# Graph network, dense stage: ScalarE writes the second layer's row biases into the node banks; input tables loaded first, on two queues

## The chip, the core and the metric

One of the cores of a Trainium2 chip runs the whole program in one launch. The metric is device time in microseconds (us), the median of several runs. TensorE is PE in the rows, VectorE DVE, ScalarE ACT, GpSimd POOL, SyncE SP. TensorE's clock has two levels, 1.2 and 2.4 GHz; a granted clock of 1.00 is the upper one throughout.

## What is computed

50000 nodes with 256 features each, 12500 edges sorted by destination. Two layers follow one another, each with a residual and a layer norm around it:

```
L0: h  = norm(x) * ln_w + ln_b
    h  = elu(gat_conv(h; W1, 8 heads of 64))        # 256 -> 512
    h2 = gat_conv(h; W2, 1 head of 256)             # 512 -> 256
    x1 = norm(x + h2)
L1: z  = x1 + segment_sum(relu(x1[src] + edge_attr), dst)
    m  = relu(z @ mW1 + mb1) @ mW2 + mb2
    out = norm(x1 + norm(x1 + relu(m)) * gamma + beta)
```

Every node has a loop to itself, and there are far fewer edges than nodes. So the kernel first computes all nodes as if they had no edges (attention then gives a node its own row back), and afterwards repairs the nodes that edges end in.

## The kernel before

`prepare` loads weights, biases and the index tables and folds them on DVE: norms' gains into weights, each float32 weight into a high and a low float32r part, biases into rows. Its loads are 25 `dma_start` on SyncE's queue, counted by one semaphore `w_in`, and behind them 9 loads of the index tables (`rows`, 97 full rows of 128 indices and short ends), counted by `tab_in`. DVE begins with the tables (L379), then waits for all of `w_in` (L402) and goes on with the weights. `row_bias` holds, in one partition the high part and in another the low part, the bias rows of the second GAT layer (kind 0) and of the MLP (kind 1), each twice; a matmul of `ones` with it (L1201) puts a bias row into all 128 partitions of a bank.

`dense` goes over the nodes in 98 groups of 512 (four rows in each of 128 partitions; the last group has 84 partitions). All five engines run the same software pipeline: a list of (lag, stage) pairs for each engine, handed to `each_group`, is the order in which that engine does its stages in every round; a stage with lag 3 works on the group that began three rounds earlier. Nothing reorders it, each engine is in order, and semaphores tie the lists together. In a round PE turns x (`turn_x`), does the four chunks of the first layer (`gat1`), the MLP's two (`mlp_hidden(m)`, `mlp_out(q)`) of an older group, turns x1 and does the second layer (`gat2(q)`). q is the half of a group, two of the four rows: `node_bank[q]` (256 columns for each row) is used in turn by `gat2(q)` and `mlp_out(q)`.

Every product is three matmuls (high x high, high x low, low x high). The high parts are made on ScalarE (`hi_of_x`, `hi_of_x1`, `elu_hi_of`, `hi_of_hidden`), the low parts on DVE (`lo_of_x`, `lo_of_x1`, `lo_of_hidden`) and on GpSimd (`elu_lo_of`). `exp_of(m)` on ScalarE and `elu_of(m)` on DVE make the activation; ScalarE also applies the norms (`norm_x`, `norm_y`, `norm_s`, `norm_ends`), DVE forms y, v and s (`make_y`, `make_v`, `make_s`), and POOL takes the roots (`rstd_of`).

`nodes` (L1200) serves both users of a node bank: first the bias matmul with start=True over all 512 columns, then the products with start=False on top. `gat2(q)` waits for all four low parts of elu and for `v_set[q]` of three groups back, which says that DVE has read the MLP's result from the bank. `hi_of_hidden(m)` on ScalarE waits, beside its operand, for `mlp_ps` of the group before (L1330), since the parts have one buffer.

Behind `dense` stand the edge stages (`gat1_softmax` to `gine`), which read the tables and `row_bias`.

## Time and profile before

| | |
|---|---|
| median of 3 runs | 3573.64 us (3573.59 to 3578.17) |
| profiled execution | 3573.93 us, span 3572.2 us |
| mean granted clock | 0.947 |
| PE busy | 3049.9 us, 85% |
| DVE busy | 2921.3 us, 82% |
| ACT busy | 2273.9 us, 64% |
| POOL busy | 2385.9 us, 67% |

The shares are means over stages with different limits. The span has a preparation of 89 us, the dense stage up to about 2130 us, and the edge stages. A matmul's duration in a row is from its start to the modelled end of its data's way through the array, and neighbours overlap; the distance between starts is what it takes of the engine.

### The profile page before, as it was taken

The page shows a single profiled execution, that of the slowest core. Times are in us where ns is not written, and L with a number is a line of the kernel's source. Part 1 is how long each engine was busy: PE and PEld are TensorE (multiplying, and loading weights), DVE is VectorE, ACT ScalarE, POOL GpSimd, SP SyncE. Part 2 cuts the span into 40 slices and gives each one's busy share as a digit, 9 for nine tenths or more (in the row PEclk, how much of TensorE's full clock was granted, in tenths as well). Part 3 has the DMA queues.
Part 4 walks back from the last instruction along what each step waited for, and adds up shares of the span by engine and source line. Part 5 has one row for each costly group of instructions (what it writes and reads, how often), then busy time and mean ns, then how long its engine had stood idle before and what let it go on. Part 6 is the DMA issues. An engine that isn't in the chain of part 4 may idle for free. (4 is left out here: it accounts for less than half of the span.)

```text
span 3572.2 us, 67543 instructions
## 1 busy us (share of the span) xinstructions
PE 3049.9 (85%) x18733; PEld 2612.4 (73%) x18733; DVE 2921.3 (82%) x5785; ACT 2273.9 (64%) x4514; POOL 2385.9 (67%) x2430
## 2 busy tenths in 40 slices
PE   0799999999999999999999992699999701658996
PEld 0688888888888888888888881588888601327775
DVE  3588888888888888888888886899999755757887
ACT  0677777777777777777777771355656401765554
POOL 0577777777777777777777761366666573767886
PEclk8899999999999999999999996899999955999999
DMA  1333333343333334334333421244344333865443
GB/s 51 113 128 126 136 138 132 128 145 133 125 138 136 132 129 145 132 125 138 135 132 130 144 101 53 72 117 120 119 122 123 95 100 91 274 223 151 147 151 98
DMA packets 292090, 458.18 MB, mean 128 GB/s; under 512 B 34680, under 2 KB 206987, under 8 KB 291800
## 3 DMA queue, kind: packets, MB, share of 16 engines
q1 hardware_dynamic: 259068, 374.80, 32.0%
q0 software_dynamic: 32928, 82.38, 6.9%
q8 instruction: 27, 0.44, 0.1%
q14 instruction: 67, 0.55, 0.1%
HBM read 205.01 MB, written 259.62 MB: 130 GB/s over the span
## 5 line engine op out<-in xcount | busy, mean ns | idle before, releaser
L1389 POOL TENSOR_TENSOR dense_elu_lo<-dense_elu,dense_elu_hi 128x512 fp32r<-128x512 f32 x392 | 519.6, 1334 | 256.7 <-ACT dense_elu_hi L1322 256.5
L1208 PE MATMUL bank<-w_part,dense_elu_lo 128*128 128x256 f32 x1568 | 441.7, 282 | 0.0
L1207 PE MATMUL bank<-w_part,dense_elu_hi 128*128 128x256 f32 x1568 | 441.3, 281 | 0.0
L1206 PE MATMUL bank<-w_part,dense_elu_hi 128*128 128x256 f32 x1568 | 441.2, 281 | 0.0
L1379 POOL TENSOR_TENSOR dense_ve_rstd_shift<-dense_ve_rstd_shift,minus_half 128x4 f32<-128x4 f32 x392 | 399.2, 1018 | 32.7
L1171 PE MATMUL bank<-dense_xt_hi,w1n_part 128*128 128x512 f32 x784 | 319.7, 408 | 5.1 <-DVE dense_xt_lo L1463 4.7
L1172 PE MATMUL bank<-dense_xt_lo,w1n_part 128*128 128x512 f32 x784 | 310.7, 396 | 0.0
L1173 PE MATMUL bank<-dense_xt_hi,w1n_part 128*128 128x512 f32 x784 | 310.2, 396 | 0.0
L1322 ACT ACTIVATE dense_elu_hi<-dense_elu 128x512 fp32r<-128x512 f32 x392 | 246.7, 630 | 94.7 <-DVE dense_elu L1483 94.7
L1207 PEld LDWEIGHTS bank<-w_part,dense_elu_hi 128*128 128x128 f32 x1568 | 296.0, 189 | 8.7
L1208 PEld LDWEIGHTS bank<-w_part,dense_elu_lo 128*128 128x128 f32 x1568 | 297.2, 190 | 0.0
L1206 PEld LDWEIGHTS bank<-w_part,dense_elu_hi 128*128 128x128 f32 x1568 | 296.8, 189 | 0.0
L1483 DVE SCALAR_TENSOR_TENSOR dense_elu<-dense_elu,bank 128x512 f32<-128x512 f32 x392 | 264.7, 675 | 31.5 <-ACT dense_elu L1311 20.4
L1311 ACT ACTIVATE dense_elu<-bank,minus_one 128x512 f32<-128x512 f32 x392 | 254.5, 674 | 9.6 <-PE bank L1173 9.6
L1427 DVE BATCH_NORM_STATS2 dense_sums<-dense_v 128x6 f32<-128x512 f32 x392 | 257.6, 698 | 0.3
L1463 DVE TENSOR_TENSOR dense_xt_lo<-bank,dense_xt_hi 128x512 fp32r<-128x512 f32 x196 | 133.7, 682 | 128.3 <-ACT dense_xt_hi L1275 128.3
L914 POOL TENSOR_TENSOR gat_messages_msg_lo<-gat_messages_msg,gat_messages_msg_hi 128x512 fp32r<-128x512 f32 x98 | 126.4, 1290 | 165.0 <-ACT gat_messages_msg_hi L857 165.0
L1206 PE MATMUL bank<-mw_part,dense_hid_hi 128*128 128x256 f32 x784 | 221.7, 283 | 0.0
L1208 PE MATMUL bank<-mw_part,dense_hid_lo 128*128 128x256 f32 x784 | 221.6, 283 | 0.0
L1207 PE MATMUL bank<-mw_part,dense_hid_hi 128*128 128x256 f32 x784 | 220.4, 281 | 0.0
L1398 POOL TENSOR_TENSOR dense_x1b<-dense_y,beta 128x1024 f32<-128x1024 f32 x98 | 214.8, 2192 | 0.0
L1292 ACT ACTIVATE dense_v<-dense_v,dense_ve_rstd_shift 128x256 f32<-128x256 f32 x392 | 202.9, 596 | 12.7 <-DVE dense_ve_rstd_shift L1434 12.7
(323 smaller groups left out, 10240.2 us busy)
## 6 DMA issues: line engine op xcount, KB each, us to landing
dense_x<-in_x SPq DMA_DIRECT2D x97, 512.0 KB
h_dram<-dense_h SPq DMA_DIRECT2D x97, 512.0 KB, 3.8
x_dram<-dense_y SPq DMA_DIRECT2D x97, 512.0 KB, 3.3
out<-dense_v SPq DMA_DIRECT2D x97, 512.0 KB, 3.1
ht_dram<-dense_ends_t SPq DMA_DIRECT2D x98, 256.0 KB, 2.1
gat_messages_ht<-ht_dram SPq DMA_DIRECT2D x98, 256.0 KB
x_own_dram<-dense_edge_ends SPq DMA_DIRECT2D x98, 128.0 KB, 2.8
ends_dram<-gat_messages_ends SPq DMA_DIRECT2D x98, 128.0 KB, 1.7
```

The costliest lines, as they stand in the source:

```text
L1171: pe.matmul(to, w[0][:, c, ch], chunk(hi[:, c, :, :]), start=(c == 0), stop=False)
L1172: pe.matmul(to, w[0][:, c, ch], chunk(lo[:, c, :, :]), start=False, stop=False)
L1173: last = pe.matmul(to, w[1][:, c, ch], chunk(hi[:, c, :, :]), start=False, stop=(c == KC - 1))
L1206: pe.matmul(part, hi[:, m, 2 * q + r, :], w[0][:, m, 0:D], start=False, stop=False)
L1207: pe.matmul(part, hi[:, m, 2 * q + r, :], w[1][:, m, 0:D], start=False, stop=False)
L1208: last = pe.matmul(part, lo[:, m, 2 * q + r, :], w[0][:, m, 0:D], start=False, stop=(r == 1 and m == chunks - 1))
L1311: act.activation(elu[item.slot(2)][:, m, :, 0:p], bank_cols(h_bank[m % 2], p), ACT.Exp, bias=k.minus_one[:, 0:1])\
L1322: act.activation(elu_hi[item.slot(2)][:, m, :, 0:p], elu[item.slot(2)][:, m, :, 0:p], ACT.Copy)\
L1379: pool.tensor_tensor(rstd[n][s][0:p, :], ve[n][s][0:p, :], k.half[0:p, :], ALU.pow)\
L1389: pool.tensor_tensor(elu_lo[s][:, m, :, 0:p], elu[s][:, m, :, 0:p], elu_hi[s][:, m, :, 0:p].bitcast(F32), ALU.subtract)\
L1427: last = dve.bn_stats(sums[n][s][0:p, q, :], two(t, q, p).rearrange("p r d -> p d r"))
L1483: dve.scalar_tensor_tensor(e, e, 1.0, bank_cols(h_bank[m % 2], p), ALU.min, ALU.max)\
```

## The change

In `dense`, the bias matmul leaves `nodes`. `mlp_out` issues it itself, `gat2` has none. In its place ScalarE has two new stages, `bias_h2(1)` and `bias_h2(0)`, that copy the bias row from SBUF (`bias_rows`, a new float32 tile, read twice over by a broadcast) into `node_bank[q]` and raise `h2_biased[q]`. The waits that `gat2` had on the bank's earlier users move with them; `gat2` waits for `h2_biased[q]`. All products of both users now have start=False on top of what is in the bank. PE runs the bias matmul once for each node bank at the beginning of the stage (`bank_ready`).

```
@@ -1143 @@ def _(pe):
             pe.wait_ge(ones_set[0], 1)
+            for bank in node_bank:
+                last = pe.matmul(bank[:, :], k.ones[:, :], k.row_bias[:, 0, :, :].rearrange("p r d -> p (r d)"),
+                                 start=True, stop=True)
+            last.then_inc(bank_ready[0], 1)
...
-            def nodes(to, q, kind, chunks, hi, lo, w):
-                pe.matmul(to[:, :], k.ones[:, :], k.row_bias[:, kind, :, :].rearrange("p r d -> p (r d)"),
-                          start=True, stop=False)
+            def nodes(to, q, chunks, hi, lo, w):
...
@@ gat2
-                    after(pe, v_set[q], item, -3)
-                    if item.i is None:
-                        after(pe, h2_set[q:q + 1], item, -1)
-                        after(pe, y_set[q:q + 1], item, -1)
-                    nodes(node_bank[q], q, 0, MC, elu_hi[s], elu_lo[s], k.w2_p).then_inc(h2_ps[q].at(item), 1)
+                    after(pe, h2_biased[q], item, 0)
+                    nodes(node_bank[q], q, MC, elu_hi[s], elu_lo[s], k.w2_p).then_inc(h2_ps[q].at(item), 1)
@@ mlp_out
+                    pe.matmul(node_bank[q][:, :], k.ones[:, :], k.row_bias[:, 1, :, :].rearrange("p r d -> p (r d)"),
+                              start=True, stop=False, skip_group_check=True)
@@ def _(act):
+            def bias_rows(q, kind, biased, item):
+                act.activation(bank_rows(node_bank[q], P), k.bias_rows[:, kind:kind + 1, :].broadcast_to([P, 2, D]), ACT.Copy)\
+                    .then_inc(biased[q].at(item), 1)
+            def bias_h2(q):
+                def stage(item, p):
+                    if not item.follows(1):
+                        act.wait_ge(bank_ready[0], 1)
+                    after(act, v_set[q], item, -3)
...
+                    bias_rows(q, 0, h2_biased, item)
@@ each_group(act, ...)
-            each_group(act, (3, norm_y), (0, norm_x), (1, exp_of(0)), (1, exp_of(3)), (4, hi_of_hidden(0)),
-                            (3, hi_of_x1(0)), (3, hi_of_x1(1)), (1, elu_hi_of(1)), (0, norm_ends), (2, copy_h2(1)),
+            each_group(act, (3, norm_y), (0, norm_x), (2, bias_h2(1)), (1, exp_of(0)), (1, exp_of(3)),
+                            (4, hi_of_hidden(0)), (2, bias_h2(0)), (3, hi_of_x1(0)), (3, hi_of_x1(1)),
+                            (1, elu_hi_of(1)), (0, norm_ends), (2, copy_h2(1)), (1, elu_hi_of(0)), (0, copy_ends),
...
```

ScalarE's order in the dense loop, from `norm_x` to `norm_ends`, before (hid_hi is `hi_of_hidden`, zt_hi `hi_of_x1`, edge_ends `norm_ends`; names in brackets are semaphores):

```order
L1292 ACTIVATE dense_xn<-dense_x,dense_ve_rstd_shift 128x256 x3
L1311 ACTIVATE dense_elu<-bank,minus_one 128x512 [waits dense_elu_lo_set0_0,dense_h_ps0_0]
L1311 ACTIVATE dense_elu<-bank,minus_one 128x512 [waits dense_elu_lo_set3_0,dense_h_ps3_0]
L1331 ACTIVATE dense_hid_hi<-bank 128x512 [waits dense_mlp_ps1_0,dense_mlp_ps0_0,dense_hid_ps0_0]
L1284 ACTIVATE dense_zt_hi<-bank 128x512 [waits dense_hid_ps1_0,dense_hid_ps0_0,dense_x1_turned_0] x2
L1322 ACTIVATE dense_elu_hi<-dense_elu 128x512 [waits dense_h2_ps1_0,dense_h2_ps0_0,dense_elu_set1_0]
L1340 ACTIVATE dense_edge_ends<-dense_edge_ends,dense_ends_shift,dense_ends_rstd 128x256 [waits dense_own_out_0,dense_ends_shift_set_0]
```

and now:

```order
L1318 ACTIVATE dense_xn<-dense_x,dense_ve_rstd_shift 128x256 x3
L1273 ACTIVATE bank<-bias_rows 128x512 [waits dense_v_set1_0]
L1337 ACTIVATE dense_elu<-bank,minus_one 128x512 [waits dense_elu_lo_set0_0,dense_h_ps0_0]
L1337 ACTIVATE dense_elu<-bank,minus_one 128x512 [waits dense_elu_lo_set3_0,dense_h_ps3_0]
L1357 ACTIVATE dense_hid_hi<-bank 128x512 [waits dense_mlp_ps1_0,dense_mlp_ps0_0,dense_hid_ps0_0]
L1273 ACTIVATE bank<-bias_rows 128x512 [waits dense_v_set0_0]
L1310 ACTIVATE dense_zt_hi<-bank 128x512 [waits dense_hid_ps1_0,dense_hid_ps0_0,dense_x1_turned_0] x2
L1348 ACTIVATE dense_elu_hi<-dense_elu 128x512 [waits dense_h2_ps1_0,dense_h2_ps0_0,dense_elu_set1_0]
L1366 ACTIVATE dense_edge_ends<-dense_edge_ends,dense_ends_shift,dense_ends_rstd 128x256 [waits dense_own_out_3,dense_ends_shift_set_0]
```

The two writes `bank<-bias_rows` stand between `norm_x` and the exp, and between the hidden part and `hi_of_x1`; all else on ScalarE keeps its place.

DVE's list is changed at two places. Before, from the sums of x to the shift of the edge ends (dense_ends_ve is `ends_variance`, zt_lo `lo_of_x1`, hid_lo `lo_of_hidden`), in the round in which x is the short last group:

```order
L1427 BN_STATS dense_sums<-dense_x 84x6 x2
L1427 BN_STATS dense_sums<-dense_v 128x6 x2
L1544 BN_STATS dense_ends_sums<-dense_edge_ends 128x6
L1483 SCALAR_TENSOR_TENSOR dense_elu<-dense_elu,bank 128x512
L1550 TENSOR_SCALAR dense_ends_ve<-dense_ends_sums 128x2
L1434 SCALAR_TENSOR_TENSOR dense_ve_rstd_shift<-dense_sums,dense_ve_rstd_shift 128x4
L1527 SCALAR_TENSOR_TENSOR dense_v<-dense_v,dense_sums,gamma 128x256 x4
L1473 TENSOR_TENSOR dense_zt_lo<-bank,dense_zt_hi 128x512
L1507 SCALAR_TENSOR_TENSOR dense_hid_lo<-bank,dense_hid_hi 128x512
L1556 SCALAR_TENSOR_TENSOR dense_ends_shift<-dense_ends_sums,dense_ends_rstd 128x2
```

and now, in the same round:

```order
L1454 BN_STATS dense_sums<-dense_x 84x6 x2
L1571 BN_STATS dense_ends_sums<-dense_edge_ends 128x6
L1454 BN_STATS dense_sums<-dense_v 128x6 x2
L1577 TENSOR_SCALAR dense_ends_ve<-dense_ends_sums 128x2
L1510 SCALAR_TENSOR_TENSOR dense_elu<-dense_elu,bank 128x512
L1461 SCALAR_TENSOR_TENSOR dense_ve_rstd_shift<-dense_sums,dense_ve_rstd_shift 128x4
L1554 SCALAR_TENSOR_TENSOR dense_v<-dense_v,dense_sums,gamma 128x256 x4
L1500 TENSOR_TENSOR dense_zt_lo<-bank,dense_zt_hi 128x512
L1583 SCALAR_TENSOR_TENSOR dense_ends_shift<-dense_ends_sums,dense_ends_rstd 128x2
L1534 SCALAR_TENSOR_TENSOR dense_hid_lo<-bank,dense_hid_hi 128x512
```

The sums of the edge ends come ahead of those of v, `ends_variance` comes ahead of elu, and `ends_shift_of` ahead of the hidden low part.

In `prepare` the 25 loads are two lists: 15 (`w_loads`: GAT weights, norm gains, attention vectors) are issued by ScalarE and counted by `w_in`; 10 (`m_loads`: the MLP's and gamma, beta) by SyncE behind the tables, counted by a new `m_in`, for which DVE waits ahead of L418. DVE gets one more copy, into `bias_rows`. SyncE's queue around the tables, before:

```order
L313 DMA prepare_mw1row<-in_L_gnn_W 128x256
L313 DMA prepare_mb2row<-in_L_gnn_b 128x256
L313 DMA prepare_mw1n<-in_L_gnn_b 1x256
L313 DMA mb_col<-in_L_gnn_b 128x2x1
L329 DMA prepare_rows<-in_src 97x128
L329 DMA prepare_rows<-in_src 1x84
```

and now:

```order
L333 DMA prepare_rows<-in_dst 96x128
L333 DMA prepare_rows<-in_dst 1x85
L335 DMA prepare_mb2row<-in_L_gnn_b 128x256
L335 DMA prepare_mw1row<-in_L_gnn_W 128x256
L335 DMA prepare_mw1n<-in_L_gnn_W 128x256
L335 DMA prepare_mw1n<-in_L_gnn_W 127x256
L335 DMA prepare_mw1n<-in_L_gnn_b 1x256
```

The tables lead the queue, and the MLP's loads follow them. The other load of 127 rows, `prepare_w1n`, is now the ninth on ScalarE's queue.

## Rows read from the trace of the kernel before

**Rows 1.** The page, part 2: busy tenths of TensorE in 40 slices

```profile
PE   0799999999999999999999992699999701658996
```

**Rows 2.** Stretches: length; busy us: PE, PEld, DVE, ACT, POOL; PEclk, DMA share, GB/s

```profile
0.00:89.00 89.00, 6.57 (x16) 3.60 (x16) 34.35 (x71) 0.00 (x0) 3.00 (x19) 0.85 0.19 52
...
400.00:1200.00 800.00, 800.00 (x5375) 709.60 (x5374) 693.98 (x1380) 627.02 (x1231) 592.35 (x617) 1.00 0.39 135
```

**Rows 3.** Groups of instructions by line, 400 to 1200 us

```profile
L1322 ACT ACTIVATE dense_elu_hi<-dense_elu 128x512 fp32r<-128x512 f32 x154 | 97.3, 632 | 39.3 <-DVE dense_elu L1483 39.3
...
L1201 PE MATMUL bank<-row_bias,ones 128*128 128x512 f32 x154 | 68.4, 444 | 0.0
...
L1266 ACT ACTIVATE dense_h<-bank 128x512 f32<-128x512 f32 x77 | 45.9, 596 | 29.4 <-DVE dense_y L1497 29.4
```

**Rows 4.** Timeline of PE in one group: start, duration, line

```profile
1001.90 1.04 PE L1150 MATMUL bank<-ident,dense_xn 128*128 128x128 f32 x8
...
1009.85 0.40 PE L1201 MATMUL bank<-row_bias,ones 128*128 128x512 f32 x1
1010.08 0.28 PE L1206 MATMUL bank<-mw_part,dense_hid_hi 128*128 128x256 f32 x1
...
1011.38 0.28 PE L1208 MATMUL bank<-mw_part,dense_hid_lo 128*128 128x256 f32 x1
...
1016.48 0.48 PE L1201 MATMUL bank<-row_bias,ones 128*128 128x512 f32 x1
1016.79 0.28 PE L1206 MATMUL bank<-w_part,dense_elu_hi 128*128 128x256 f32 x1
1016.91 0.28 PE L1207 MATMUL bank<-w_part,dense_elu_hi 128*128 128x256 f32 x1
```

**Rows 5.** Timeline of ScalarE in the same group; idle before in brackets

```profile
1011.74 0.60 ACT L1331 ACTIVATE dense_hid_hi<-bank 128x512 fp32r<-128x512 f32 x1 [0.72 <-issue]
1012.24 2.07 ACT L1292 ACTIVATE dense_y<-dense_y,dense_ve_rstd_shift 128x256 f32<-128x256 f32 x4
1014.21 2.07 ACT L1292 ACTIVATE dense_xn<-dense_x,dense_ve_rstd_shift 128x256 f32<-128x256 f32 x4
1016.18 1.24 ACT L1311 ACTIVATE dense_elu<-bank,minus_one 128x512 f32<-128x512 f32 x2
1017.32 0.58 ACT L1331 ACTIVATE dense_hid_hi<-bank 128x512 fp32r<-128x512 f32 x1
...
1020.80 1.10 ACT L1340 ACTIVATE dense_edge_ends<-dense_edge_ends,dense_ends_shift,dense_ends_rstd 128x256 f32<-128x256 f32 x2 [1.42 <-DVE dense_ends_shift L1556]
```

**Rows 6.** Timeline of DVE in the same group

```profile
1000.53 0.68 DVE L1473 TENSOR_TENSOR dense_zt_lo<-bank,dense_zt_hi 128x512 fp32r<-128x512 f32 x1
...
1007.26 0.69 DVE L1463 TENSOR_TENSOR dense_xt_lo<-bank,dense_xt_hi 128x512 fp32r<-128x512 f32 x1 [1.33 <-ACT dense_xt_hi L1275]
...
1016.88 0.69 DVE L1483 SCALAR_TENSOR_TENSOR dense_elu<-dense_elu,bank 128x512 f32<-128x512 f32 x1
```

**Rows 7.** Timeline of DVE in the preparation

```profile
46.57 0.43 DVE L379 CAST prepare_rows_f<-prepare_rows 98x512 f32<-98x512 int32 x1 [46.57 <-DMA prepare_rows<-in_dst]
...
51.31 0.36 DVE L404 COPY prepare_lnb_cols<-prepare_lnb 128x128 f32<-128x128 f32 x2
...
87.90 0.15 DVE L460 TENSOR_SCALAR att_const<-prepare_prod 128x1 f32<-128x1 f32 x1
```

**Rows 8.** Table by stretches of the preparation (columns as in rows 2)

```profile
16.00:32.00 16.00, 0.00 (x0) 0.00 (x0) 0.00 (x0) 0.00 (x0) 0.00 (x0) 1.00 0.10 32
38.00:46.00 8.00, 0.00 (x0) 0.00 (x0) 0.00 (x0) 0.00 (x0) 0.00 (x0) 1.00 0.10 25
```

**Rows 9.** DMA queues and issues, 0 to 60 us

```profile
q1 hardware_dynamic: 5190, 4.58, 28.5%
...
prepare_w1n<-in_L_gnn_W SPq DMA_DIRECT2D x1, 254.0 KB
...
prepare_rows<-in_dst SPq DMA_DIRECT2D x2, 48.5 KB
```

More of the change, by code:

```diff
@@ L176, in build @@
         k.row_bias = sb("row_bias", [P, 2, 2, D], F32R)
+        k.bias_rows = sb("bias_rows", [P, 2, D])
         k.ones = sb("ones", [P, P], F32R)
@@ new lines, in prepare @@
+        m_loads = [
+            (mb2row[:, :], m_b2.partition_broadcast(P)),
+            (mw1row0[:, :], m_w1[0:1, :].rearrange("a n -> (a n)").partition_broadcast(P)),
+            (mw1n[:, 0, :], m_w1[1:P + 1, :]),
+            (mw1n[0:P - 1, 1, :], m_w1[P + 1:D, :]),
+            (mw1n[P - 1:P, 1, :], row(m_b1)),
+            (k.mw2[:, :, :], m_w2.rearrange("(c p) n -> p c n", p=P)),
+            (k.mw1[:, :, :], m_w1.rearrange("(c p) n -> p c n", p=P)),
+            (k.gamma[:, :], gamma.partition_broadcast(P)),
+            (k.beta[:, :], beta.partition_broadcast(P)),
+            (k.mb1_col[:, :], m_b1.rearrange("(c p) -> p c", p=P)),
+        ]
@@ L315, in _ @@
+            with nc.allow_non_contiguous_dma(reason="columns of biases, last rows"):
                 sp.wait_ge(tab_set[0], 1)
@@ L329, in _ @@
                     sp.dma_start(to, of).then_inc(tab_in[0], 16)
+                for to, of in m_loads:
+                    sp.dma_start(to, of).then_inc(m_in[0], 16)
                 sp.wait_ge(dv[0], 1)
@@ L1016, in dense @@
         h2_out, x1_out, o_out = sem("h2_out", 2), sem("x1_out", 4), sem("o_out", 2)
+        h2_biased, bank_ready = [sem(f"h2_biased{j}") for j in range(2)], sem("bank_ready")
         x1_set, x1b_set, a_set, s_set, o_set = (
@@ L1205, in nodes @@
                         part = to[:, r * D:(r + 1) * D]
[L1206 to L1207 removed]
+                        pe.matmul(part, hi[:, m, 2 * q + r, :], w[0][:, m, 0:D], start=False, stop=False, skip_group_check=True)
+                        pe.matmul(part, hi[:, m, 2 * q + r, :], w[1][:, m, 0:D], start=False, stop=False, skip_group_check=True)
                         last = pe.matmul(part, lo[:, m, 2 * q + r, :], w[0][:, m, 0:D], start=False,
[L1209 removed]
+                                         stop=(r == 1 and m == chunks - 1), skip_group_check=True)
                 return last
@@ L1260, in _ @@
         def _(act):
+            def bias_rows(q, kind, biased, item):
[6 more added lines that the diff above has]
+                    after(act, v_set[q], item, -3)
+                    if item.i is None:
+                        after(act, h2_set[q:q + 1], item, -1)
+                        after(act, y_set[q:q + 1], item, -1)
+                    bias_rows(q, 0, h2_biased, item)
+                return stage
             def copy_h2(q):
@@ L1561, in _ @@
                             (6, make_v(1)), (2, elu_of(1)), (5, lo_of_hidden(1)), (6, make_v(0)), (0, x_sums),
-                            (6, v_sums), (1, ends_sums_of), (2, elu_of(0)), (1, ends_variance), (7, shift_of("s")),
-                            (6, gain), (4, lo_of_x1(0)), (5, lo_of_hidden(0)), (1, ends_shift_of), (2, elu_of(3)),
+                            (1, ends_sums_of), (6, v_sums), (1, ends_variance), (2, elu_of(0)), (7, shift_of("s")),
+                            (6, gain), (4, lo_of_x1(0)), (1, ends_shift_of), (5, lo_of_hidden(0)), (2, elu_of(3)),
                             (0, shift_of("x")))
```

71 lines of the change are left out of this document (30 added, 41 removed).

## The prediction, made before the changed kernel ran

> **What bounds the kernel now.** I read the slices of the page first [rows 1]: TensorE's digit is 9 in every slice from the third to the twenty-fourth, the dense stage, and 0 in the first. The table by stretches makes both sharper [rows 2]: from 400 to 1200 us PE is busy all 800 us at granted clock 1.00, while DVE stands at 87% and ScalarE at 78% (627 us, so it idles 4.5 us of a group). Until 89 us PE does 6.6 us of work and ScalarE none. So there are two places: the dense loop, one group every 20.8 us (the bias matmul L1201 runs 154 times in 800 us, four to a group [rows 3]), and the 89 us of preparation. The stages behind are not edited.
>
> **The dense loop: what leaves PE.** Two of the four bias matmuls of a group go, those of `gat2`. The mean of 444 ns [rows 3] overlaps the neighbours; what one costs is the distance to the next start: 1009.85 to 1010.08, 0.23 us in the flow, and 1016.48 to 1016.79, 0.31 us, right behind the transposes of `turn_x1` [rows 4]. I read the 0.08 us more as a weight load that is not hidden at that place; it falls on whatever comes first there. So 0.23 us per matmul, 0.46 us a group, 45 us over 98 groups, is the most that PE can give back, if it never waits for the replacement.
>
> **What ScalarE gets.** Two ACTIVATEs of 128x512 f32 from SBUF to PSUM. No row of ScalarE here writes PSUM. The nearest rows of the same size are SBUF to SBUF, 632 ns, and PSUM to SBUF, 596 ns [rows 3]; in a run of ScalarE's operations the next starts 0.50 us (1011.74 to 1012.24) to 0.57 us (two exp from 1016.18 to 1017.32) later [rows 5]. I take 0.60 us to the end, near the middle of the two rows, and 0.52 us to the next start: 1.04 us a group, onto an engine that idles 4.5. The work fits; the place decides.
>
> **Place of the first bias write.** At 1011.74 ScalarE starts `hi_of_hidden(1)` after 0.72 us of idle [rows 5]. The row says "issue", but by the code it waits there for the previous group's `mlp_out(0)`, whose last matmul starts at 1011.38 and ends at 1011.66 [rows 4]. From there ScalarE runs without a gap: hidden 0.50, `norm_y` 1.97, `norm_x` 1.97, free at 1016.18. `bias_h2(1)` goes in here and ends at 1016.78. A waiter follows a little behind (ScalarE above by 0.08 us; I estimate 0.05 for PE), so 1016.83. Meanwhile PE, from the same 1011.66, is ready at 1016.48. It waits 0.35 us, and all that is behind it in its order too. Its first real matmul then stands at 1016.83 and its second at 1017.03 (0.12 us and the bare 0.08), where before they stood at 1016.79 and 1016.91. For q = 1 a wait takes the place of the matmul, and 0.12 us are lost on top. Both ways start from the same event, 5.17 us long through ScalarE and 4.82 us on PE, so this comes back in every group.
>
> **The second bias write** follows two exp and one hidden part and ends at about 1018.9; PE wants it 24 matmuls after 1016.83, at 1019.8. It is covered with 0.9 us to spare, and its 0.23 us is won. Net 0.23 - 0.12 = 0.11 us a group; 98 groups: **11 us**. Were the write's end at 0.72 us (above all rows of this size) it would be nothing; at 0.50 us, 0.21 us a group, 20 us.
>
> **Who notices what is later on ScalarE.** exp comes 0.52 us later, so DVE's `elu_of(0)`, at 1016.88 now [rows 6], does too; the new DVE order takes the short `ends_variance` ahead of it into the hole, which I count at 0.07 us, and the rest of DVE's round is 0.45 us late. It ends in `lo_of_x1(1)`, for which PE's `turn_x` waits: it ends at 1001.21 and `turn_x` starts at 1001.90 [rows 4, 6]. Of 0.69 us of slack 0.24 remain, less the 0.11 won. This chain does not bind, but it caps the gain at 0.24 us a group, 24 us in all, however short the bias write is. Behind the second write ScalarE is 1.04 us late, which ends in the 1.42 us idle before `norm_ends` [rows 5]. Ahead of that stands the high part of elu chunk 1, and behind it GpSimd's `elu_lo_of(1)` and the rstd of v, then DVE's `make_s`: late too, but DVE has 1.33 us of idle in front of its second L1463 [rows 6] to take it up. The wait for `make_v` three groups back, now on ScalarE, holds nothing: PE, which made it until now, started without idle at 1016.48.
>
> The Trainium skill ("ScalarE: Activation LUTs", Step-by-step: what each stage is for) says that ScalarE reaches PSUM sooner than SBUF; the trace has only reads of PSUM, 596 against 632 ns. By that rule the write would be at the short end and the loop's gain nearer 20 us than 11.
>
> **Preparation.** SyncE issues 25 loads, then 9 for the index tables, and DVE's first instruction waits for the tables until 46.57 us [rows 7]. Its work on them lasts until 51.31; from there, where it first needs weights, it is 36.7 us to the end at 88.05. The change adds one copy of 512 columns, 0.43 us by the first row of the group: 37.1 us. So the stage will end 37.1 us after the later of (weights landed) and (tables landed + 4.7).
> How fast can they land? From 16 to 32 us and from 38 to 46 us the DMA share is 0.10 at 25 to 32 GB/s [rows 8], little over one of 16 engines. The sizes fit: 254 KB of w1n in the one stretch, with the like transfer of mw1n of half the size behind it, and the tables of about 48.5 KB in the other [rows 9], three of them. At 24 GB/s that is 10.6, 5.3 and together about 6 us; the second stretch is 8 us long, so I take 7.5. The rest, 4.05 of 4.58 MB [rows 9], goes over 16 engines at 16 times the rate in some 10.5 us. By the sizes the ScalarE queue has 2.7 MB of it (7.0 us), SyncE's behind the tables 1.4 MB (3.5 us). If the two queues work side by side, the weights are there after their own 17.6 us and some 3 us of start and landing, at 21 us: the stage ends at 58, 30 us earlier. If the narrow transfers of both queues take turns on one engine, all is done at 34 + 3 = 37 us and the weights, some way before the last, at 34: end at 71, **17 us** earlier. If the tables land last, 37 + 4.7: end at 79, 9 us earlier. I take 34 us, because the narrow transfers followed one another in the trace and did not overlap. The MLP's loads are asked for 11 us into DVE's stretch and the `z_bias` row later; both I count as covered, since all transfers end at 37 us.
>
> The Trainium skill ("DMA: Bandwidth & Descriptors", Why a DMA increments its semaphore by 16 and not by 1) puts 127 rows on one engine, always the lowest-numbered of the core's; by that the queues share it and the end is 71, not 58. The share of 0.10 agrees with one engine; which one, no row tells.
>
> **Sum.** The profiled execution took 3573.93 us (span 3572.2, 1.7 around it); the median of the runs is 3573.64. 3573.9 - 11 - 17 = **3546 us**.
>
> **Rivals.**
> Full gain: ScalarE always has the bank ready, 45 us in the loop: 3512. For it: ScalarE idles 4.5 us a group. Against: its way starts at PE's own `mlp_out(0)`, and the `lo_of_x1` chain caps it. Chance 0.10.
> No gain in the loop: the write ends at 0.72 us or more, or the DVE chain and the write bind in turn; preparation stays: 3557, or 3565 if the tables land last. Chance 0.15.
> Slower: ScalarE's 1.04 us go through GpSimd's in-order queue into rstd of v, `make_s`, `make_y(0)` and the sums, and eat the 1.33 us before L1463. It decides when that part of DVE comes more than 1.33 us later than now: what is above reaches `gat1(1)` on PE and stays in every round. At 0.3 us a group that is +29, less 17: 3586. Chance 0.08, and 0.07 that it only eats up the rest (3570).
> My forecast, with its own range 3528 to 3560: 0.60.
>
> **Range.** 3518 to 3566 leaves out the slower rival, its milder form, and much of the full gain, about 2 in 10. A measurement of this kernel tells about 0.2%, 7 us, from no change. Faster by more 0.85, within 0.07, slower 0.08.
>
> **What would show it.** Right: in the dense loop PE idle, about 0.3 us a group, before the first `gat2` matmul of q = 1, released by ScalarE's bias write, and none before q = 0; a period of 20.7 us; bias rows on ScalarE of about 0.6 us; DVE's first instruction well before 46 us and the first dense load at about 72 us. Wrong: no PE idle there, an idle released by DVE, bias rows above 0.7 us, or weights landed at 21 us.

## The result, and the profile after

The changed kernel takes 3564.62 us (3561.32 to 3566.74), the kernel before beside it 3575.76 us: ratio 0.9968, 95% interval [0.9958, 0.9979]. So 11 us were won where 28 were forecast (3573.9 less 3546). The profiled execution has a span of 3562.3 us, 9.9 below that of before.

The loop's stretch of the changed kernel, columns as in rows 2:

```profile
400.00:1200.00 800.00, 793.39 (x5304) 693.11 (x5304) 746.27 (x1381) 665.54 (x1305) 583.56 (x612) 1.00 0.38 133
```

TensorE was busy all 800 us [rows 2]; now it idles 6.6 us. ScalarE has 38 us more, about what the 76 writes cost at 0.52 us each, but DVE, which got no work in the loop, has 52 us more. DVE is what to follow. Groups by line of the same stretch (busy us, mean ns | idle before):

```profile
L1564 DVE SCALAR_TENSOR_TENSOR dense_v<-dense_v,dense_ve_rstd_shift,dense_x1b 128x256 f32<-128x256 f32 x156 | 105.8, 741 | 9.8 <-issue 9.8
L1348 ACT ACTIVATE dense_elu_hi<-dense_elu 128x512 fp32r<-128x512 f32 x153 | 96.6, 631 | 55.6 <-DVE dense_elu L1510 55.6
L1292 ACT ACTIVATE dense_h<-bank 128x512 f32<-128x512 f32 x77 | 45.8, 595 | 58.6 <-DVE dense_y L1524 58.6
L1273 ACT ACTIVATE bank<-bias_rows 128x512 f32<-128x512 f32 x76 | 44.8, 589 | 0.0
L1577 DVE TENSOR_SCALAR dense_ends_ve<-dense_ends_sums 128x2 f32<-128x2 f32 x38 | 22.2, 585 | 0.0
```

and of the kernel before:

```profile
L1537 DVE SCALAR_TENSOR_TENSOR dense_v<-dense_v,dense_ve_rstd_shift,dense_x1b 128x256 f32<-128x256 f32 x152 | 63.0, 471 | 0.0
...
L1550 DVE TENSOR_SCALAR dense_ends_ve<-dense_ends_sums 128x2 f32<-128x2 f32 x38 | 6.1, 162 | 0.0
```

The bias write takes 589 ns, as forecast (600). But `make_s` went from 471 to 741 ns and `ends_variance` from 162 to 585, with the same operands and sizes: 43 and 16 us more of DVE; `ends_shift` gave some back (13.7 to 5.8 us).

TensorE of the changed kernel over a group (to set beside rows 4), start, duration, idle before in brackets:

```profile
999.87 1.03 PE L1163 MATMUL bank<-ident,dense_y 128*128 128x128 f32 x8
...
1013.38 0.50 PE L1184 MATMUL bank<-dense_xt_hi,w1n_part 128*128 128x512 f32 x1
...
1013.95 0.39 PE L1186 MATMUL bank<-dense_xt_hi,w1n_part 128*128 128x512 f32 x1
1014.18 0.40 PE L1184 MATMUL bank<-dense_xt_hi,w1n_part 128*128 128x512 f32 x1
...
1014.65 0.40 PE L1186 MATMUL bank<-dense_xt_hi,w1n_part 128*128 128x512 f32 x1
...
1020.74 1.04 PE L1163 MATMUL bank<-ident,dense_y 128*128 128x128 f32 x8
...
1021.95 0.36 PE L1218 MATMUL bank<-w_part,dense_elu_hi 128*128 128x256 f32 x1 [0.17 <-ACT bank L1273]
```

One period is 20.87 us here (999.87 to 1020.74, the starts of `turn_x1`). On the mean of the groups between 400 and 1200 us it is 20.86, before it was 20.83, and the forecast was 20.71. The matmul at 1021.95 waits for the bias write, as forecast: it starts 1.21 us behind `turn_x1`, where the bias matmul started 0.79 us behind it (1.14 were forecast). The profile counts 0.17 us of that as idle, since the transposes' modelled end lies later. The matmul at 1013.38, first of `gat1(1)`, is where a second loss sits: from it to its L1186 are 0.57 us, where the next chunk has 0.47. What held it stands in the waits between 400 and 1200 us (us in total, times, longest). PEld, which loads the weights of that matmul, waits for DVE's low part of x:

```profile
PEld bank L1184 <- DVE dense_xt_lo L1490: 9.7, 38, 0.3
...
PE bank L1218 <- ACT bank L1273: 6.6, 38, 0.2
```

ScalarE in the same group, to set beside rows 5:

```profile
1016.78 0.60 ACT L1357 ACTIVATE dense_hid_hi<-bank 128x512 fp32r<-128x512 f32 x1 [0.41 <-issue]
...
1021.22 0.59 ACT L1273 ACTIVATE bank<-bias_rows 128x512 f32<-128x512 f32 x1
1021.74 1.25 ACT L1337 ACTIVATE dense_elu<-bank,minus_one 128x512 f32<-128x512 f32 x2
```

The write stands where it should and the next operation starts 0.52 us later, also as forecast. It ends at 1021.81 and PE starts at 1021.95: the waiter follows by 0.14 us, not by 0.05.

DVE and GpSimd of the changed kernel in that group, to set beside rows 6:

```profile
1007.45 2.71 DVE L1564 SCALAR_TENSOR_TENSOR dense_v<-dense_v,dense_ve_rstd_shift,dense_x1b 128x256 f32<-128x256 f32 x4 [0.25 <-issue]
...
1012.05 1.27 DVE L1490 TENSOR_TENSOR dense_xt_lo<-bank,dense_xt_hi 128x512 fp32r<-128x512 f32 x2
...
1021.70 0.66 DVE L1577 TENSOR_SCALAR dense_ends_ve<-dense_ends_sums 128x2 f32<-128x2 f32 x1
...
1008.42 1.46 POOL L1416 TENSOR_TENSOR dense_elu_lo<-dense_elu,dense_elu_hi 128x512 fp32r<-128x512 f32 x1 [1.07 <-ACT dense_elu_hi L1348]
...
1020.14 2.19 POOL L1425 TENSOR_TENSOR dense_x1b<-dense_y,beta 128x1024 f32<-128x1024 f32 x1
```

`make_s` (the row at 1007.45) takes 2.71 us for its four instructions, while GpSimd's `elu_lo_of` runs from 1008.42 to 1009.88. `ends_variance` ends at 1022.36, right behind `add_beta` (20.14 + 2.19 = 22.33). In the kernel before the same pairs stood otherwise:

```profile
1001.73 1.66 DVE L1537 SCALAR_TENSOR_TENSOR dense_v<-dense_v,dense_ve_rstd_shift,dense_x1b 128x256 f32<-128x256 f32 x4
...
1020.41 0.36 DVE L1556 SCALAR_TENSOR_TENSOR dense_ends_shift<-dense_ends_sums,dense_ends_rstd 128x2 f32<-128x2 f32 x1
...
1003.13 1.41 POOL L1389 TENSOR_TENSOR dense_elu_lo<-dense_elu,dense_elu_hi 128x512 fp32r<-128x512 f32 x1 [1.84 <-ACT dense_elu_hi L1322]
...
1019.46 1.29 POOL L1389 TENSOR_TENSOR dense_elu_lo<-dense_elu,dense_elu_hi 128x512 fp32r<-128x512 f32 x1 [0.80 <-ACT dense_elu_hi L1322]
```

`elu_lo_of` then started 1.40 us behind the start of `make_s`, which was nearly over; now it starts 0.97 us behind, and the fourth instruction of `make_s` falls into it. One victim was already there in the kernel before: `ends_shift`, 0.36 us, ends at 1020.77, where `elu_lo_of` ends (1020.75).

The durations of the single instructions of `make_s` in the loop, min/median/max ns, first of the changed kernel:

```profile
L1564 DVE SCALAR_TENSOR_TENSOR dense_v<-dense_v,dense_ve_rstd_shift,dense_x1b x156: 476/483/1526, 402.7 to 1196.3; 128x256 f32<-128x256 f32 x156
```

then of the kernel before:

```profile
L1537 DVE SCALAR_TENSOR_TENSOR dense_v<-dense_v,dense_ve_rstd_shift,dense_x1b x152: 468/471/475, 418.6 to 1190.3; 128x256 f32<-128x256 f32 x152
```

The median hardly moved, so it isn't that all run slower. The mean of 741 ns is that of three at 0.48 us and one at 1.52: one of four stands still while GpSimd works.

The preparation, to set beside rows 7 and 8; DVE's timeline:

```profile
27.57 0.43 DVE L385 CAST prepare_rows_f<-prepare_rows 98x512 f32<-98x512 int32 x1 [27.57 <-DMA prepare_rows<-in_dst]
...
35.60 0.36 DVE L410 COPY prepare_lnb_cols<-prepare_lnb 128x128 f32<-128x128 f32 x2 [3.31 <-DMA prepare_att<-in_L_gnn_att_dst]
...
72.04 0.15 DVE L468 TENSOR_SCALAR att_const<-prepare_prod 128x1 f32<-128x1 f32 x1
```

and what all DMA queues moved in its first 40 us, one number for each us:

```profile
GB/s 0 16 244 290 237 242 335 284 159 148 66 24 23 23 24 25 23 24 23 75 149 141 144 23 23 22 18 80 206 146 205 343 358 247 108 34 23 20 3 0
```

The weights are there at 35.6 us (forecast 34), the stage ends at 72.19 in place of 88.05: 15.9 us won, 17 forecast. There are still stretches at 18 to 25 GB/s, 12 us of them ahead of 35.6.

### The profile page after: what moved, and what is told of

It reads as the page before. It is cut to its first block and busy times, and to the rows that moved or that the text cites. A ratio compares the mean times of both kernels' runs of the same rounds, so it can differ in the third digit from the quotient of the medians.

```text
span 3562.3 us, 67360 instructions
## 1 busy us (share of the span) xinstructions
PE 3040.5 (85%) x18539; PEld 2576.3 (72%) x18539; DVE 3048.2 (86%) x5786; ACT 2374.4 (67%) x4710; POOL 2371.2 (67%) x2430
## 5 line engine op out<-in xcount | busy, mean ns | idle before, releaser
L1184 PE MATMUL bank<-dense_xt_hi,w1n_part 128*128 128x512 f32 x784 | 327.8, 418 | 5.1 <-DVE dense_xt_lo L1490 4.7
L1186 PE MATMUL bank<-dense_xt_hi,w1n_part 128*128 128x512 f32 x784 | 310.0, 395 | 0.0
L1564 DVE SCALAR_TENSOR_TENSOR dense_v<-dense_v,dense_ve_rstd_shift,dense_x1b 128x256 f32<-128x256 f32 x392 | 260.3, 727 | 23.8 <-issue 23.7
L1403 POOL TENSOR_SCALAR dense_ve_rstd_shift<-dense_sums 128x4 f32<-128x4 f32 x392 | 77.1, 197 | 297.1 <-DVE dense_sums L1454 274.2
L1292 ACT ACTIVATE dense_h<-bank 128x512 f32<-128x512 f32 x196 | 116.6, 595 | 148.5 <-DVE dense_y L1524 148.5
```

Source lines behind the costliest of these rows:

```text
L1184: pe.matmul(to, w[0][:, c, ch], chunk(hi[:, c, :, :]), start=(c == 0), stop=False)
L1186: last = pe.matmul(to, w[1][:, c, ch], chunk(hi[:, c, :, :]), start=False, stop=(c == KC - 1))
L1564: last = dve.scalar_tensor_tensor(v[s][0:p, r, :], v[s][0:p, r, :], rstd["v"][s][0:p, r:r + 1], x1b[s][0:p, r, :], ALU.mult, ALU.add)
```

## The experiments

No run leaves anything out of what is computed; the edits change order or the cutting of loads only. E1 and E9 start from the kernel before, all others from the changed one. The period is the mean distance between the starts of `turn_x` one group apart, over the 36 to 39 groups between 400 and 1200 us; E4, E5 and E13 each had one group there that was 0.3 to 1.2 us longer, which is left out. The texts written ahead of the runs use the distance of a single group, up to 0.03 us off this mean.

| | edit | median us | ratio to before [95%] | period |
|---|---|---|---|---|
| changed | | 3564.62 | 0.9968 [0.9958, 0.9979] | 20.86 |
| E1 | before, loads on two queues only | 3557.79 | 0.9954 [0.9937, 0.9970] | 20.82 |
| E3 | bias write ahead of `norm_x` | 3562.39 | 0.9967 [0.9955, 0.9980] | 20.86 |
| E4 | `rstd_of("y")` ahead of `elu_lo_of(0)` | 3559.40 | 0.9957 [0.9943, 0.9971] | 20.78 |
| E5 | E3 and E4 | 3554.39 | 0.9943 [0.9926, 0.9959] | 20.71 |
| E7 | E5, `elu_of(0)` ahead of `ends_variance` | 3547.56 | 0.9923 [0.9906, 0.9939] | 20.68 |
| E8 | narrow loads split | 3545.92 | 0.9922 [0.9905, 0.9938] | 20.86 |
| E9 | E1, narrow loads split | 3545.17 | 0.9917 [0.9900, 0.9933] | 20.82 |
| E10 | E7 and E8 | 3532.76 | 0.9881 [0.9865, 0.9898] | 20.69 |
| E6 | DVE's list as before | 3607.00 | 1.0093 [1.0076, 1.0110] | 21.34 |
| E11 | E7, `norm_x` behind exp | 3602.59 | 1.0081 [1.0064, 1.0098] | 21.28 |
| E12 | E11 and E8 | 3586.33 | 1.0033 [1.0020, 1.0045] | 21.28 |
| E13 | E10, `norm_y` ahead of `hi_of_hidden(1)` | 3570.59 | 0.9988 [0.9979, 0.9998] | 21.16 |
| E14 | E13, `ends_shift_of` behind `elu_of(3)` | 3500.25 | 0.9788 [0.9772, 0.9805] | 20.36 |
| E15 | E6, `ends_shift_of` behind `elu_of(3)` | 3564.21 | 0.9965 [0.9951, 0.9979] | 20.86 |

**E1: the loads alone.** The new `prepare` in the kernel before.

```
-            dve.wait_ge(w_in[0], n_w * 16)
+            dve.wait_ge(w_in[0], len(w_loads) * 16)
...
+            dve.wait_ge(m_in[0], len(m_loads) * 16)
             v.tensor_copy(row_b[:, 1, 0:D], mb2row[:, :])
```

> The kernel before with the new preparation alone (two lists of loads on two queues, tables first; no bias write on ScalarE, dense stage as before). If the whole gain of the change is the preparation's and the dense loop loses (both theories): DVE's stretch of the preparation ends about 72 us instead of 88, the dense period stays at 20.82 us, and the time is about 15.5 us below before, that is 4 to 6 us below the changed kernel. If the two-queue loading itself disturbed the dense stage, the period would grow and the time equal the changed kernel's.

18 us under the kernel before, and 7 us under the changed kernel. The loads carry the whole gain; the dense edit as it stands gives nothing. What it costs, the medians leave open: 7 us by this pair, 1 by E8 and E9 below, which differ in the dense edit alone. The traces put it at the 0.03 us a group of the periods, 3 us, and the last `turn_x1` starts at 2135.9 us in the changed kernel and at 2136.0 in E1.

**E3 and E4: the two waits of TensorE, one each.**

```
-            each_group(act, (3, norm_y), (0, norm_x), (2, bias_h2(1)), (1, exp_of(0)), (1, exp_of(3)),
+            each_group(act, (3, norm_y), (2, bias_h2(1)), (0, norm_x), (1, exp_of(0)), (1, exp_of(3)),
```

> The changed kernel with the first bias write one place earlier on ScalarE, between norm_y and norm_x; computation and all other lists as in the changed kernel. Theory A (PE's wait for the bias write is what costs; my prediction's): the write is ready 2 us before PE wants it, PE's wait before the first gat2 goes, and the period falls by about 0.4 us, from 20.87 to 20.45, 35 to 40 us in all. Theory B (the chain hidden part, norms, bias, exp on ScalarE, then DVE through a lengthened make_s to lo_of_x, then gat1(1) on PE, binds as well): the wait before gat2 goes and comes back in front of gat1(1); the period stays within 0.05 us of 20.87 and the time within 5 us of the changed kernel.

Theory B came out: the wait for the bias write goes, the period stays. PE waits for `lo_of_x(0)` 12.9 us in place of 9.7, and 11.6 us ahead of `turn_x`; the row of this second wait names no releaser, but `turn_x` needs `lo_of_x1(1)`, which ends 0.15 us ahead of it. What PE saves at one place it waits out at the next.

```
-(2, elu_lo_of(0)), (3, rstd_of("y")), (0, gather_ends)
+(3, rstd_of("y")), (2, elu_lo_of(0)), (0, gather_ends)
```

> The changed kernel with one swap in GpSimd's list: rstd of y ahead of elu_lo_of(0), so that this subtraction no longer runs while DVE does make_s. Theory B: make_s on DVE (four operations of 256 columns) falls from 741 ns each towards the 471 ns of the kernel before, lo_of_x comes about 1 us earlier, PE's load idle before gat1(1) goes, and what is left is the wait for the bias write: period about 20.80, some 6 us less in all. If make_s is slow for another reason (its own wait or operands), it stays at about 740 ns and nothing changes. Theory A says nothing of make_s and expects 20.87.

Now `elu_lo_of(0)` no longer runs beside `make_s`. The same durations, of E4:

```profile
L1564 DVE SCALAR_TENSOR_TENSOR dense_v<-dense_v,dense_ve_rstd_shift,dense_x1b x156: 468/479/487, 406.4 to 1198.2; 128x256 f32<-128x256 f32 x156
```

No instruction of 1.5 us is left, PE's wait for `lo_of_x(0)` is gone and the time falls by 5 us where theory B had 6. So the overlap with `elu_lo_of(0)` is what stretched `make_s` and cost PE that wait: 0.08 us of the period. `ends_variance` rose to 940 ns: `add_beta` now runs across it for longer.

**E5 and E7: both, and `ends_variance` out of the way.**

> Both edits, the first bias write ahead of norm_x and rstd of y ahead of elu_lo_of(0). Theory B: each bound is taken away, so this gains more than the two alone together: PE waits at neither place, period about 20.4 us, 40 us or more below the changed kernel. Theory A: the same time as with the early bias write alone, about 20.45 in both.

E5 gains 10 us on the changed kernel where theory B had 40 or more: the period is 20.71, not 20.4. Both waits are gone, but `ends_variance` now takes 1009 ns beside `add_beta`, and PE waits ahead of `turn_x` instead.

```
-(1, ends_variance), (2, elu_of(0))
+(2, elu_of(0)), (1, ends_variance)
```

> The run with both edits (bias write ahead of norm_x, rstd of y ahead of elu_lo_of(0)) and one swap more, in DVE's list: elu_of(0) ahead of ends_variance again, as in the kernel before. In the run with both edits ends_variance took 1009 ns instead of 162, its end coming with the end of GpSimd's add of beta, and PE's load sat idle 0.36 us a group before turn_x. If DVE's operation on SBUF waits for GpSimd's (the shared-access theory), elu_of(0), which starts with an operand in PSUM and ran at 0.67 us beside GpSimd, now starts when exp is done, 0.25 us earlier; the period falls from 20.71 to about 20.45 and the time by 20 us or more. If ends_variance is slow for its own reasons, the period stays at 20.71.

`ends_variance` is at 0.17 us again, but the period is 20.68, not the 20.45 expected, and 7 us were won, not 20. E7's timeline shows what holds it (the last row is cut short by the end of the view):

```profile
1012.75 0.60 ACT L1357 ACTIVATE dense_hid_hi<-bank 128x512 fp32r<-128x512 f32 x1 [0.85 <-issue]
...
1017.71 1.24 ACT L1337 ACTIVATE dense_elu<-bank,minus_one 128x512 f32<-128x512 f32 x2
...
1018.41 0.69 DVE L1510 SCALAR_TENSOR_TENSOR dense_elu<-dense_elu,bank 128x512 f32<-128x512 f32 x1 [0.66 <-ACT dense_elu L1337]
...
1022.75 0.68 DVE L1500 TENSOR_TENSOR dense_zt_lo<-bank,dense_zt_hi 128x512 fp32r<-128x512 f32 x1
...
1023.58 0.63 PE L1163 MATMUL bank<-ident,dense_xn 128*128 128x128 f32 x4
```

It is a closed way, a path of waits that comes back to where it began. From `turn_x` (1023.58 - 20.68 = 1002.90) PE comes to the end of `mlp_out(0)`, and `hi_of_hidden(1)` starts: 9.85 us. From there through `norm_y`, bias write, `norm_x` and exp to `elu_of(0)`: 5.66. From there through DVE to `lo_of_x1(1)` and the next `turn_x`: 5.17.

These three add up to 20.68 by construction, so the sum proves nothing. That the way binds is told by its joints, at each of which an engine stands idle until the one before is done: ScalarE 0.85 us, DVE 0.66, and PE's weight load 0.31 ahead of `turn_x`, which starts 0.15 us behind the end of `lo_of_x1(1)` (1023.43). This last distance tells the runs apart. In E3, E5, E6, E7, E10, E11, E12 and E13 it is 0.15 us in every group between 400 and 1200 us, so there `turn_x` waits for that low part. It is 0.70 on the mean before, 0.28 in the changed kernel and in E4, 0.21 in E15 and 0.64 in E14: there something else sets the period.

**E8, E9, E10: the preparation's narrow transfers.** The two loads of 127 rows become 112 and 15, the three of 97 rows become 96 and 1:

```
-            (w1n[0:P - 1, 1, :], g_w1[P + 1:D, :]),
+            (w1n[0:112, 1, :], g_w1[P + 1:P + 113, :]),
+            (w1n[112:P - 1, 1, :], g_w1[P + 113:D, :]),
...
-                    (rows[0:T - 1, 0, :], src[0:full].rearrange("(t e) -> t e", e=P)),
+                    (rows[0:96, 0, :], src[0:96 * P].rearrange("(t e) -> t e", e=P)),
+                    (rows[96:T - 1, 0, :], row(src[96 * P:full])),
```

> The changed kernel with the narrow transfers cut: each of 127 rows into 112 and 15, each of 97 rows into 96 and 1; same bytes to the same places, dense stage as in the changed kernel. If these five transfers, each on a single DMA engine one behind the other, set when tables and weights land (my reading), the tables land before 18 us instead of 27.6, the weights before 22 instead of 35.6, and DVE's stretch ends near 56 us instead of 72: 14 to 18 us less in all. If the number of loads or the total of bytes sets it, nothing changes.

> The dense stage of the kernel before, with the two lists of loads and the cut transfers. It shows what the bias write is worth: period 20.82 us, and a time 14 to 18 us below the run with the two lists alone (3557.8), about 3542. The version with all edits should lie 30 us or more below this one if the shared-access theory holds.

> All edits together: bias write ahead of norm_x, rstd of y ahead of elu_lo_of(0), elu_of(0) ahead of ends_variance, cut transfers. The gains of the loop and of the preparation do not touch each other, so it should be the run with elu first less 14 to 18 us: about 3515.

E8's DVE in the preparation:

```profile
12.45 0.43 DVE L390 CAST prepare_rows_f<-prepare_rows 98x512 f32<-98x512 int32 x1 [12.45 <-DMA prepare_rows<-in_dst]
20.43 0.36 DVE L415 COPY prepare_lnb_cols<-prepare_lnb 128x128 f32<-128x128 f32 x2 [3.28 <-DMA prepare_att<-in_L_gnn_att_dst]
56.93 0.15 DVE L473 TENSOR_SCALAR att_const<-prepare_prod 128x1 f32<-128x1 f32 x1
```

The tables land 15.1 us earlier than in the changed kernel and the stage ends at 57.08 in place of 72.19. The stretch from 8 to 16 us has DMA share 0.94 at 244 GB/s, where the changed kernel had 0.20 at 62 GB/s, and 0.10 at 30 from 12 to 20 us. So the few engines on which the narrow transfers ran, of either queue, set the end. The Trainium skill ("DMA: Bandwidth & Descriptors", Why a DMA increments its semaphore by 16 and not by 1) has the rule: a transfer runs on the largest number of engines up to 16 that divides its rows, so on one engine for 127 and for 97 rows, and on 16 for 112 and 96. The runs agree, though no row tells the engines apart.

E8 won 19 us (14 to 18 expected), E9 13 us on E1 (14 to 18 expected). E10 lies 15 us under E7, as the split alone gives, and 12 us under E9. The 3515 of its text and the 30 us below E9 rested on E7's 20.45, and missed with it.

**E6: DVE's list as before.** The change had altered it too, and I had counted only 0.07 us a group for that.

```
-(1, ends_sums_of), (6, v_sums), (1, ends_variance), (2, elu_of(0)), (7, shift_of("s"))
+(6, v_sums), (1, ends_sums_of), (2, elu_of(0)), (1, ends_variance), (7, shift_of("s"))
...
-(1, ends_shift_of), (5, lo_of_hidden(0)), (2, elu_of(3))
+(5, lo_of_hidden(0)), (1, ends_shift_of), (2, elu_of(3))
```

> The changed kernel with DVE's list alone as it was (v_sums ahead of ends_sums_of, elu_of(0) ahead of ends_variance, lo_of_hidden(0) ahead of ends_shift_of); ScalarE's bias writes stay. Theory (make_s is late because ScalarE's writes made GpSimd's elu_lo_of(0) run beside it; DVE's list is not what cost): make_s stays stretched at about 2.7 us a group, the wait of PE for lo_of_x(0) stays, and ends_variance behind elu_of(0) is short again (about 0.17 in place of 0.58 us); the period is 20.80 to 20.87, the median 3558 to 3565. Rival (DVE's new list costs the gain): make_s is back at 1.7 us, the period falls to 20.71, 11 us under the changed kernel.

Both theories missed: it is 42 us slower than the changed kernel. E6 is also E1 with nothing but the bias writes put in, and against E1 it is 49 us slower. So the writes alone, with DVE's order left as it was, lose 49 us, and the new order of DVE wins 42 of them back. Its timeline:

```profile
1004.31 0.69 DVE L1510 SCALAR_TENSOR_TENSOR dense_elu<-dense_elu,bank 128x512 f32<-128x512 f32 x1 [0.66 <-ACT dense_elu L1337]
...
1007.84 0.87 DVE L1583 SCALAR_TENSOR_TENSOR dense_ends_shift<-dense_ends_sums,dense_ends_rstd 128x2 f32<-128x2 f32 x1
...
1007.41 1.29 POOL L1416 TENSOR_TENSOR dense_elu_lo<-dense_elu,dense_elu_hi 128x512 fp32r<-128x512 f32 x1 [1.32 <-ACT dense_elu_hi L1348]
...
1010.13 1.06 PE L1163 MATMUL bank<-ident,dense_xn 128*128 128x128 f32 x8 [0.35 <-DVE dense_zt_lo L1500]
```

`make_s` is whole again (471 ns each), but `ends_shift`, 0.14 us of work on 128x2, takes 0.87 us and ends when `elu_lo_of` does, at 1008.70. From `elu_of(0)` to `turn_x` are 5.82 us. The first two pieces of the way measure 9.85 and 5.66 us here too, as in E7, so the third alone makes the period 21.34. Against E7 DVE has 0.73 us more to do for `ends_shift`, and the period is 0.66 longer.

**E11 and E12: exp ahead of `norm_x`.**

```
-(3, norm_y), (2, bias_h2(1)), (0, norm_x), (1, exp_of(0)), (1, exp_of(3)),
+(3, norm_y), (2, bias_h2(1)), (1, exp_of(0)), (1, exp_of(3)), (0, norm_x),
```

> e7 with norm_x on ScalarE moved behind exp_of(0) and exp_of(3), 1.97 us. Theory (what holds e7 at 20.68 is the way norm_y, bias write, norm_x, exp, elu_of(0), then DVE's round to lo_of_x1(1), for which turn_x waits): exp comes 1.97 us earlier, PE's 0.30 us before turn_x goes, and with it the period falls to 20.40 to 20.50: 20 to 27 us under e7, so 3521 to 3528. Rival (DVE's own work in the round, 18.1 us and more where it runs beside GpSimd, or norm_x itself for turn_x is next in line at once): the idle stays or moves, period 20.6 to 20.8, 3540 to 3555.

> e11 and the preparation's split transfers together. The two do not touch: 15 us under e11, whatever e11 gives; with theory's 20.40 to 20.50 that is 3505 to 3513, with the rival's 3525 to 3540.

Also a miss, and E11 is 55 us above E7. E11's timeline:

```profile
1020.82 0.69 ACT L1337 ACTIVATE dense_elu<-bank,minus_one 128x512 f32<-128x512 f32 x1 [0.49 <-PE bank L1186]
...
1003.70 0.69 DVE L1500 TENSOR_TENSOR dense_zt_lo<-bank,dense_zt_hi 128x512 fp32r<-128x512 f32 x1 [0.73 <-ACT dense_zt_hi L1310]
...
1006.82 1.06 PE L1163 MATMUL bank<-ident,dense_xn 128*128 128x128 f32 x8 [0.43 <-DVE dense_zt_lo L1500]
```

`exp_of(3)` now stands ahead of its operand (`gat1(3)`), ScalarE waits 0.49 us for it with `norm_x` behind, and `hi_of_x1(0)` is late for DVE, which idles 0.73 us for it. The end of the way is the same, `lo_of_x1(1)` and `turn_x`; that it is entered here by way of `hi_of_x1(0)` is read from these rows and was not tried by a run. E12 shows only that the parts add: 16.3 us under E11, 15 expected.

**E13: `norm_y` into ScalarE's idle time ahead of `hi_of_hidden(1)`.** It starts from E10. `hi_of_hidden(1)` stood last in ScalarE's list with lag 3 and now stands behind `norm_y` with lag 4, so the two have changed places.

```
-            each_group(act, (3, norm_y), (2, bias_h2(1)), (0, norm_x), (1, exp_of(0)), (1, exp_of(3)),
+            each_group(act, (3, norm_y), (4, hi_of_hidden(1)), (2, bias_h2(1)), (0, norm_x), (1, exp_of(0)), (1, exp_of(3)),
...
-                            (3, hi_of_hidden(1)))
...
-(5, lo_of_hidden(1)), (6, make_v(0)), (0, x_sums),
+(6, make_v(0)), (0, x_sums), (5, lo_of_hidden(1)),
```

> e10 (all four edits, 3532.76 us, period 20.69) with ScalarE's way between PE's mlp_out(0) and exp_of(0) made shorter: norm_y goes ahead of hi_of_hidden(1), into the 0.70 us in which ScalarE waits there for mlp_out(0), and lo_of_hidden(1) on DVE behind make_v(0) and x_sums. Theory (what still holds the loop is the way mlp_out(0), hi_of_hidden(1), norm_y, bias write, norm_x, exp, elu_of(0), DVE's round, lo_of_x1(1), turn_x; e11 failed since exp there waited for gat1(0) and norm_x then pushed hi_of_x1): exp starts 0.7 us earlier against mlp_out(0), PE's 0.3 us ahead of turn_x goes, period 20.36 to 20.50, 19 to 32 us under e10: 3501 to 3514. Rival (DVE's or GpSimd's own order binds, not ScalarE's way): the period stays at 20.6 to 20.8, 3525 to 3543.

A miss: 3501 to 3514 were expected, and it is 38 us slower than E10. Its timeline again shows one short operation behind a long one of GpSimd:

```profile
1019.19 0.69 DVE L1514 SCALAR_TENSOR_TENSOR dense_elu<-dense_elu,bank 128x512 f32<-128x512 f32 x1 [0.34 <-ACT dense_elu L1342]
...
1022.51 1.25 DVE L1587 SCALAR_TENSOR_TENSOR dense_ends_shift<-dense_ends_sums,dense_ends_rstd 128x2 f32<-128x2 f32 x1 [0.19 <-POOL dense_ends_rstd L1446]
...
1022.45 1.28 POOL L1420 TENSOR_TENSOR dense_elu_lo<-dense_elu,dense_elu_hi 128x512 fp32r<-128x512 f32 x1
...
1025.77 1.07 PE L1168 MATMUL bank<-ident,dense_xn 128*128 128x128 f32 x8 [0.59 <-DVE dense_zt_lo L1504]
```

`ends_shift` starts 0.06 us behind `elu_lo_of` and is held for all of it. From `elu_of(0)` to `turn_x` are 6.58 us.

**E14 and E15: that one operation moved**, in E13 and in E6:

```
-(1, ends_shift_of), (5, lo_of_hidden(0)), (2, elu_of(3)),
+(5, lo_of_hidden(0)), (2, elu_of(3)), (1, ends_shift_of),
```

> e13 with ends_shift_of on DVE moved from ahead of lo_of_hidden(0) to behind elu_of(3). Theory (the loop is held by DVE's way from elu_of(0) to lo_of_x1(1), and in e13 ends_shift's 1.25 us beside GpSimd's elu_lo_of lay in it, 1.1 us over its 0.14 alone): behind elu_of(3) it starts when elu_lo_of is about over and takes 0.14 to 0.4 us; elu_of(0) to turn_x falls from 6.58 to about 5.5, PE's 0.60 us ahead of turn_x goes, the period falls from 21.14 to 20.4 to 20.6: 3500 to 3520. Rival (something else came late with e13's edit, GpSimd's queue or lo_of_hidden(1)): the period stays above 20.9, 3550 and more.

> e6 (3607.0 us, period 21.35) with ends_shift_of likewise moved behind elu_of(3). Theory: ends_shift's 0.87 us beside elu_lo_of were what put e6 behind; elu_of(0) to turn_x falls from 5.82 to about 5.2, PE's 0.35 us ahead of turn_x goes, the period is 20.8 to 21.0: 3555 to 3575. Rival (in e6 the order of the sums is what costs): period at 21.2 and more, 3590 and more.

Both came out as the theory had it: one entry of a list, moved by a few places, gives 70 us in E13 and 43 us in E6. E14's timeline:

```profile
1008.33 1.03 PE L1168 MATMUL bank<-ident,dense_y 128*128 128x128 f32 x8
...
1028.69 1.04 PE L1168 MATMUL bank<-ident,dense_y 128*128 128x128 f32 x8
...
1013.38 0.27 DVE L1587 SCALAR_TENSOR_TENSOR dense_ends_shift<-dense_ends_sums,dense_ends_rstd 128x2 f32<-128x2 f32 x1
```

and its table by stretches:

```profile
400.00:1200.00 800.00, 800.00 (x5433) 712.20 (x5432) 713.66 (x1418) 676.50 (x1334) 601.80 (x629) 1.00 0.39 136
```

TensorE is busy all 800 us again and the period is 20.36: the 20.82 of E9 less twice 0.23. E14 stands 45 us under E9, which has the same preparation and PE's bias matmuls: the 45 us that the prediction called the most that PE can give back. In E9 PE is busy all 800 us too, so order alone had nothing to win there; it takes the bias writes and the order together. E14 is 2.1% faster than the kernel before. E15 comes down to 20.86, the changed kernel's period, where `make_s` is held (2.71 us at 1011.47) and PE's weight load waits 0.3 us for `lo_of_x(0)`, as in the changed kernel. So with the bias writes in, each of the three lists (changed, E6, E15) has one such collision, at one place or another.

## Why the prediction was right, and where it failed

**Preparation (-17): right in size, at -15.9, with some luck.** That the narrow transfers of both queues take turns on few engines was the reading taken, and E8 and E9 bear it out. But the 34 us until the weights land (35.6 measured) were a sum with two wrong terms that offset each other. The wide transfers were put at 16 times 24 GB/s, 10.5 us for 4.05 MB; E8's stretch without narrow ones moves 244 GB/s, by which it would be 16.6 us (an estimate from that row). And the narrow ones were counted one by one, 23.4 us with nothing beside them, while the row of GB/s above has only 12 us at their rate: for the rest of their time the wide ones ran beside them.

**What PE gives back (0.46 us a group at most): held**, by E14's 20.36.

**Cost and place of the bias write: held** in its duration (589 ns), its distance to the next start (0.52) and in where PE waits. The follower's delay was mis-sized: 0.14 us measured, 0.05 estimated. From `turn_x1` to the second product are 1.40 us (999.87 to 1001.27), before 1.22: 0.18 lost, 0.12 forecast.

**The failed step is "DVE has 1.33 us of idle in front of its second L1463 [rows 6] to take it up".** I had the 1.04 us of ScalarE go through GpSimd to `make_s` and weighed them as lateness only. Lateness also changes what runs beside what: `make_s` moved towards GpSimd's `elu_lo_of` (from 1.40 to 0.97 us between their starts) until its last instruction fell into it. That cost 1.05 us of DVE (2.71 against 1.66), on top of the lateness, and the 1.33 us were gone: the two L1490 now follow without a gap, and PE waits. E4, one swap in GpSimd's list that ends the overlap, ends PE's wait too.

In PE's own starts, on the mean of the groups, q = 0 now has 0.24 us less, q = 1 has 0.18 more and `gat1(1)` 0.09 more: 0.03 us a group more in all, about +3 us where -11 was forecast. Of the rivals, the milder form of "slower", in which the lateness only eats up the gain, is nearest to what the loop did; it had a chance of 0.07. The full form's price of 0.3 us a group was not reached here. E6, with DVE's old order, went past it: 0.51.

**The "full gain" rival** was turned down because the way through `lo_of_x1(1)` caps it at 0.24 us a group. The cap is real, and in the order of E7 it is tighter than that: 0.15 us (20.83 to 20.68). The 0.69 us of slack were counted down to nothing, while in no run does `turn_x` come closer than 0.15 us behind the low part. What moves the cap is order: E14 has the full 0.46.

**DVE's list counted at 0.07 us: mis-sized.** With the bias writes in, it is worth 42 us (E6), since it moves `ends_shift` out from under `elu_lo_of`. The row that tells it stood in the trace of before: 0.36 us for an operation on 128x2, ending where GpSimd's does. The prediction did not draw on it.

So where -28 was forecast, the two traces have -16 from the preparation, +2 in the dense stage (the loop's +3, and 1 less at its ends) and +4 behind the last `turn_x1`, -10 in all; the medians say -11. Nothing was edited in that last part, which takes 1420 to 1426 us over the sixteen traces, so the 4 us are most likely scatter; no run shows another cause.
